# Another order for the opening of a gated attention and expert block: loads in parts, similarity rows once, and new engine lists

## The diff under test

- The expert and fc2 matrices are loaded in four parts each, interleaved, with one semaphore a part; the first `expert_fc2` waits part by part. The fc1 load goes from ScalarE's queue at the norms to SyncE's queue behind the similarity rows of three sequences.
- Each sequence's similarity rows are broadcast once instead of three times (only the two last partitions differ between taps); VectorE and ScalarE copy them for the other taps.
- VectorE weighs all three taps of sequences 0 and 1, GpSimd those of 2 and 3; before, GpSimd did two taps and VectorE one of every sequence. `xattn_first` takes tap by tap, and odd sequences use a bank pair in `psR`.
- Five up tiles enter their scale by a maximum on VectorE in place of squares on ScalarE. The squares of the product of expert and fc2 and its scale move into the first up half; the attention and gate weights' scale moves behind the attentions.
- The lists of ScalarE, VectorE, TensorE and SyncE in the opening are put in another order.

```diff
@@ SyncE
+            def load_first_sims(j):
+                rows = sim_dram[:, T * j:T * j + T]
+                S = S_first[j % 3]
+                sp.dma_start(S[0][0:G * GROUP, :],
+                             rows.rearrange("(a g) t -> a g t", a=1).broadcast_to([GROUP, G, T]))\
+                    .then_inc(sim_first[j], 16)
+                for k, ends in enumerate((slice(0, 2), slice(0, 3, 2), slice(1, 3))):
+                    sp.dma_start(S[k][G * GROUP:, :], rows[ends, :]).then_inc(sim_first[j], 16)
...
-            sp.dma_start(ET, w_expert).then_inc(e_in, 16)
-            sp.dma_start(fc2_raw, w_fc2.rearrange("(m p) h -> p m h", p=P)).then_inc(f2_in, 16)
+            for k in range(LT):
+                sp.dma_start(ET[:, k, :], w_expert[:, k]).then_inc(ef_in[k], 16)
+                sp.dma_start(fc2_raw[:, k, :], w_fc2[P * k:P * k + P, :]).then_inc(ef_in[k], 16)
...
             for j in range(3):
-                load_sims(0, j)
-            sp.wait_ge(t_rdy, G)
-            sp.wait_ge(t_first, 1)
-            load_sims(0, 3)
+                load_first_sims(j)
+            sp.dma_start(fc1_flat, w_fc1.rearrange("p t k -> p (t k)")).then_inc(f1_in, 16)
+            sp.wait_ge(t_first, G)
+            load_first_sims(3)
             for k in range(2):
                 load_up(k)
+            sp.wait_ge(t_rdy, 2 * G)
+            for k in range(2, 4):
+                load_up(k)
             sp.wait_ge(w2_done, LT)
             for k in range(6, 8):
                 load_up(k)
-            sp.wait_ge(t_rdy, 3 * G)
-            sp.wait_ge(t_first, 3)
-            for k in range(2, 4):
-                load_up(k)
@@ GpSimd
-            for j in range(BB):
+            for j in range(2, BB):
                 weigh(0, j)
@@ VectorE
+            def weigh_first(j):
+                dve.wait_ge(s_sem(0, j), sims_loads(0, j))
                 dve.wait_ge(f_rdy, j + 1)
+                for k in range(G):
+                    if k == 1:
+                        dve.tensor_copy(s_of(0, j)[k][0:G * GROUP, :], s_of(0, j)[0][0:G * GROUP, :])
+                        dve.drain()
+                    if k == 2:
+                        dve.wait_ge(s_copied, j + 1)
+                    dve.tensor_tensor(U_first[j][:, k, :], f_b[j][:, k:k + T], s_of(0, j)[k],
+                                      ALU.mult).then_inc(t_first, 1)
+            def up_max(n):
+                it = UP_MAX[n]
+                dve.wait_ge(upraw_in[it // 2], 16)
+                dve.tensor_reduce(um[:, n:n + 1], up_raw(it), AX.XY, ALU.max, apply_absolute_value=True)
...
+            weigh_first(0)
+            weigh_first(1)
...
+            combine(0, 0)
+            norm_scale(WF1, 1)
+            dve.drain().then_inc(scale_rdy, 1)
+            combine(0, 1)
+            fc1_los(0, 2)
+            first_xt_lo(0, 0)
+            first_xt_lo(0, 1)
+            fc1_los(2, LT)
+            combine(0, 2)
+            first_xt_lo(1, 0)
+            first_xt_lo(1, 1)
+            combine(0, 3)
...
+            up_max(0)
+            up_max(1)
+            first_xt_lo(2, 0)
+            first_xt_lo(2, 1)
+            up_max(2)
+            first_xt_lo(3, 0)
+            first_xt_lo(3, 1)
+            up_max(3)
+            up_max(4)
+            up_maxima()
+            lat_lo(0, 0)
@@ ScalarE
             f_rows(0, 0)
+            copy_sims(0, (2,))
             f_rows(0, 1)
+            copy_sims(1, (2,))
             w2_evac(1)
...
+            copy_sims(2, (1, 2))
+            f_rows(0, 2)
+            w2_evac(2)
             act.wait_ge(f1_in, 16)
             act.activation(fc1_junk, fc1_flat, ACT.Square, accum_out=amx[:, WF1:WF1 + 1])
...
+            f_rows(0, 3)
+            copy_sims(3, (1, 2))
...
+            for it in (6, 7, 12, 13, 8):
                 up_square(it)
@@ TensorE
             expert_fc2(0)
             expert_fc2(1)
-            norm_over_rows(WX, 2, 1)
             expert_fc2(2)
             xattn_first(0)
+            xattn_first(1)
+            norm_over_rows(WF1, 1, 2)
             expert_fc2(3)
-            norm_over_rows(WF1, 1, 2)
-            xattn_first(1)
             turn_first(0, 0)
             turn_first(0, 1)
             xattn_first(2)
...
             xattn_first(3)
+            pe.wait_ge(comb, 6)
+            norm_over_rows(WX, 2, 1)
             pe.wait_ge(xt_rdy, 4)
             pe.wait_ge(w2_out, LT)
-            for t in range(2):
+            for t in range(LT):
+                if t == 2:
+                    turn_first(2, 0)
+                    turn_first(2, 1)
+                    pe.wait_ge(comb, 2 * BB)
+                if t == 3:
+                    turn_first(3, 0)
+                    turn_first(3, 1)
                 pe.wait_ge(fc1_rdy, t + 1)
                 tile(slot(t), t, slice(0, PAIR))
```

More of the change, by code:

```diff
@@ L139, in flamingo_block @@
         nmx = sb("nmx", [P, IT], F32)
+        um = sb("um", [P, 5], F32)
         fro = sb("fro", [P, LT + IT], F32)
@@ L166, in flamingo_block @@
         turn_bank = [psP[:, 2, :], psM[:, :]]
-        norm_at = {WX: psP[:, 2, 8:10], WF1: psM[:, 500:501], WUP: psM[:, 0:IT], W2E: psM[:, 501:502],
+        w2_bank = [psS, psR, psS, psS]
+        x_first_bank = [[psP[:, h, :] for h in range(2)], [psR[:, HALF * h:HALF * h + HALF] for h in range(2)]]
+        norm_at = {WX: psP[:, 1, 8:10], WF1: psM[:, 500:501], WUP: psM[:, 0:IT], W2E: psM[:, 501:502],
                    WDN: psP[:, 2, 1:2]}
@@ L175, in flamingo_block @@
         small_in, g_in, gb_in = sem("small_in"), sem("g_in"), sem("gb_in")
-        e_in, f2_in, f1_in = sem("e_in"), sem("f2_in"), sem("f1_in")
+        ef_in = [sem(f"ef_in{k}") for k in range(LT)]
+        f1_in = sem("f1_in")
         upraw_in = [sem(f"upraw_in{k}") for k in range(IT // 2)]
@@ L206, in flamingo_block @@
         f_rdy, t_rdy, f_hi, f_lo_v, f_lo_p = sem("f_rdy"), sem("t_rdy"), sem("f_hi"), sem("f_lo_v"), sem("f_lo_p")
+        s_copied, um_rdy = sem("s_copied"), sem("um_rdy")
         t_first = sem("t_first")
@@ L222, in flamingo_block @@
         EARLY = NSLOT - NR
+        W2_SQUARE = {0: (0, 2), 1: (2, 3), 2: (3, 4)}
+        W2_SUM_T, W2_SCALE_T = 3, 5
+        UP_MAX = (14, 15, 9, 10, 11)
         W2_SPLIT = {8: (0, 1), 9: (1, 2), 12: (2, 3), 13: (3, 4)}
@@ L246, in sims_loads @@
             if isinstance(m, int) and m == 0:
-                return S_IN
+                return 64
             return S_IN * m if j == 0 else S_IN * (G * m - G + j)
@@ L344, in first_up_half @@
                 sp.wait_ge(tr_done, 2 * BB)
+                for c in range(5):
+                    load_dn_first(c)
                 sp.wait_ge(wx_rdy, 1)
                 sp.wait_ge(gate_w_rdy, 1)
-                for c in range(6):
-                    load_dn_first(c)
+                load_dn_first(5)
                 for it in range(IT):
@@ L497, in weigh @@
                 pool.wait_ge(s_sem(m, j), sims_loads(m, j))
-                if first and j >= 2:
+                if first:
                     pool.wait_ge(p_done, 2 * (j - 1))
-                if first:
-                    for n, k in enumerate(T_ORDER[0:2]):
+                    for k in range(G):
+                        if k > 0:
+                            pool.wait_ge(s_copied, 2 + 2 * (j - 2) + k)
                         pool.tensor_tensor(U_first[j % 2][:, k, :], f_b[j % 2][:, k:k + T], s_of(m, j)[k],
-                                           ALU.mult).then_inc(t_rdy, n + 1)
+                                           ALU.mult).then_inc(t_rdy, 2)
                     return
@@ L616, in f_rows @@
                     if j >= 2:
-                        act.wait_ge(t_rdy, G * (j - 1))
-                        act.wait_ge(t_first, j - 1)
+                        act.wait_ge(t_first, G * (j - 1))
                     act.activation(f, home[:, j, :], ACT.Identity, bias=rs_x[:, 1, j:j + 1],
@@ L662, in take_s, with lat_hi @@
                 act.activation(y[:, :], psS[:, :], ACT.Copy, scale=c_s).then_inc(s_evac, 1)
+            def lat_hi(t):
+                act.activation(lat[:, t, 0, :], up_bank[t % NR], ACT.Copy, scale=2.0 ** LAT_SHIFT)\
+                    .then_inc(l_hi, 1)
             def up_half(n, phase_a, first=False):
@@ L669, in up_half @@
                     if t < LT:
-                        act.activation(lat[:, t, 0, :], bank, ACT.Copy, scale=2.0 ** LAT_SHIFT)\
-                            .then_inc(l_hi, 1)
+                        if not (first and t == 0):
+                            lat_hi(t)
                     else:
@@ L694, in up_half @@
                             w2_split_hi(l)
+                        for l in range(*W2_SQUARE.get(t, (0, 0))):
+                            w2_squares(l)
                         for c in DN_SQUARE.get(t, ()):
@@ L759, in down_half, with fc1_his @@
                             .then_inc(out_done, 16)
+            def fc1_his(t0, t1):
+                act.wait_ge(scale_rdy, 1)
+                for t in range(t0, t1):
```

(146 more changed lines are left out.)

## What the kernel has to compute

```python
# 1: a three-tap convolution over the normalised x, each tap weighted by a cosine similarity
sim = stack([cos(e, left(e)), cos(e, e), cos(e, right(e))])      # e = ctx_4096; three rows of 1024 a sequence
x = x + tanh(g_xattn) * einsum(unfold3(layernorm(x)) * repeat(sim, C), w_flat)
# 2: shared expert plus routed experts in a latent space, on layernorm(x)
h = relu(hid @ up_w) ** 2
shared = h @ down_w
routed = ((hid @ fc1_w) @ expert_w) * sum(top2(hid @ gate_w)) @ fc2_w
x = x + tanh(g_ffn) * layernorm(shared + routed)
```

## Where the time went without the edit

| | |
|---|---|
| time, median of 3 | 1007.38 us (1007.09 to 1008.39) |
| time of the profiled execution | 1008.68 us |
| its span | 1006.5 us |
| TensorE busy | 948.0 us (94%) |
| VectorE busy | 484.1 us (48%) |
| ScalarE busy | 323.2 us (32%) |
| GpSimd busy | 324.5 us (32%) |
| mean granted TensorE clock | 0.985 |

### Profiler output for the unedited kernel

How to read it: one execution, slowest core, us unless ns; L and a number is a source line. 1 busy time by engine, 2 the same in 40 slices (tenths; PEclk the granted TensorE clock), 3 DMA queues, 4 the chain that set the end, 5 groups by cost and what they waited for, 6 DMA issues and landing times.

```text
span 1006.5 us, 12367 instructions
## 1 busy us (share of the span) xinstructions
PE 948.0 (94%) x4562; PEld 441.6 (44%) x4562; DVE 484.1 (48%) x845; ACT 323.2 (32%) x441; POOL 324.5 (32%) x149
## 2 busy tenths in 40 slices
PE   2898799969999999999999999999999999999995
PEld 1346544434444444444444444444444444444442
DVE  6366588896466244455574244455574222221112
ACT  2457777553322112233332112233332112211111
POOL 4250224045954233033763333033763200001110
PEclk9899999979999999999999999999999999999998
DMA  8797797323234354423225244422225222200001
GB/s 347 206 312 262 296 384 279 113 80 105 85 96 139 106 180 152 143 90 84 58 93 144 99 160 152 141 92 84 59 90 145 77 94 102 84 1 7 15 21 42
DMA packets 63999, 131.28 MB, mean 130 GB/s; under 512 B 35266, under 2 KB 35394, under 8 KB 62658
## 3 DMA queue, kind: packets, MB, share of 16 engines
q1 hardware_dynamic: 62786, 126.07, 38.7%
q10 hardware_dynamic: 1152, 4.39, 1.2%
HBM read 105.09 MB, written 19.07 MB: 123 GB/s over the span
## 4 chain that ended last, share of the span: by engine, by line
PE 81%; DVE 9%; ACT 2%; DMA 2%; issue 2%; DVEq 2%; POOL 1%; SPq 0%; ACTq 0%; POOLq 0%
PE psS L1328 31%; PE psR L1278 18%; PE psS L1278 16%; PE psR L1338 8%; PE psP L1246 5%; PE psP L1259 2%; DVE ring L1055 1%; DVE s L893 1%; DVE hid L1106 1%; DVE s L897 1%; DMA sim_scratch<-simo 1%; PE psR L1384 1%; DMA sim_side<-sim_scratch 1%; DVEq L1092 1%; ACT hid L765 1%
## 5 line engine op out<-in xcount | busy, mean ns | idle before, releaser
L1328 PE MATMUL psS<-big,hid 128*128 128x512 f16 x1536 | 337.6, 381 | 8.9 <-issue 8.6
L1328 PEld LDWEIGHTS psS<-big,hid 128*128 128x128 f16 x1536 | 150.5, 98 | 191.4 <-issue 11.7
L1278 PE MATMUL psS<-xT,ring 128*128 128x512 f16 (+1 forms) x912 | 191.7, 370 | 3.0 <-DVE xT L1001 1.7
L1278 PE MATMUL psR<-xT,ring 128*128 128x512 f16 (+1 forms) x912 | 190.0, 368 | 0.0
L1278 PEld LDWEIGHTS psS<-xT,ring 128*128 128x128 f16 x912 | 89.8, 99 | 102.5 <-issue 4.8
L1278 PEld LDWEIGHTS psR<-xT,ring 128*128 128x128 f16 x912 | 89.2, 98 | 97.2
L517 POOL TENSOR_TENSOR y<-y,lgb 128x1024 f32<-128x1024 f32 x15 | 39.3, 2617 | 251.7 <-ACT y L655 251.7
L1019 DVE SCALAR_TENSOR_TENSOR y<-psR,rw,y 128x1024 f32<-128x1024 f32 x15 | 19.2, 1282 | 140.6 <-PE psR L1338 140.6
L1338 PE MATMUL psR<-w,lgb 128*128 128x512 f16 x384 | 85.5, 379 | 0.0
L488 POOL TENSOR_TENSOR sides<-scr 128x1024 f32<-128x1024 f32 x12 | 29.3, 2440 | 141.6 <-DMA scr<-in_ctx 141.6
L507 POOL TENSOR_TENSOR ring<-f_buf,ring 128x1024 f32<-128x1024 f32 x18 | 39.2, 2177 | 100.8 <-ACT f_buf L623 68.8
(11 more groups left out here) (196 smaller groups left out, 989.0 us busy)
## 6 DMA issues: line engine op xcount, KB each, us to landing
ring<-pair_scratch SPq DMA_DIRECT2D x60, 512.0 KB, 3.4
ring<-sim_scratch SPq DMA_DIRECT2D x18, 504.0 KB
big<-in_w_up SPq DMA_DIRECT2D x8, 1024.0 KB, 13.7
out_rows<-y SPq DMA_DIRECT2D x15, 512.0 KB, 3.0
hid<-in_w_down SPq DMA_DIRECT2D x14, 512.0 KB, 7.7
big<-in_w_down SPq DMA_DIRECT2D x14, 512.0 KB, 8.2
pair_scratch<-ring SPq DMA_DIRECT2D x12, 512.0 KB, 7.0
sim_side<-sim_scratch SPq DMA_DIRECT2D x11, 504.0 KB
```

What stands on the lines that cost most here:

```text
L1278: mm = pe.matmul(up_bank[t % NR][:, cols], rows[:, a, k, :], xT[:, k, b, cols], start=(k == 0 and a == 0 and b == 0), stop=(k == KB - 1 an ...
L1328: mm = pe.matmul(psS[:, HALF * h:HALF * h + HALF], hT[:, i, a, P * j:P * j + P], dn[:, i, b, HALF * h:HALF * h + HALF], start=(i == 0 and ...
```

## Timing with the edit

Run time went down by 1.5%.

The changed kernel takes 992.21 us, the median of 4 (990.04 to 993.36), against 1007.24 us for the kernel before on the same chip: a ratio of 0.9848, 95% interval 0.9832 to 0.9864, or 15 us (1.5%) less. The profiled execution has a span of 990.8 us. A few executions come out slow as a whole (one of 1026.23 us, with the fc1 load moved back alone, at a granted clock of 0.938); all times and ratios here are of the others.

What follows compares the result with a forecast made beforehand. The prediction took the first 214 us as not bound by TensorE's own work, with VectorE setting the up half's end. Savings of 15 to 17 plus 4 to 6, less 2, about 20 us, gave 987 us, range 979 to 997.

Steps and rivals of the forecast that it cites:

- TensorE is kept fed from the first product on: Opening: first product ends near 20 us, TensorE's list at about 64, fc1 tiles start at 68 to 71; worth 15 to 17.
- A further 4 to 6 us until VectorE enters the up half: Fc1 tiles to up half: five squares moved to VectorE and expert squares into the up half save another 4 to 6 us.
- VectorE sets the end of the up half, so the shift passes through: End of the up half: VectorE is still behind when TensorE runs dry, so the start's shift passes through, less some 2 us.
- The up half takes back "some 2 us": Up half: VectorE now does the expert scale inside it, which costs some 2 us of the start's shift.
- The rival: Opening and up half: VectorE and ScalarE wait on one another, up weights come late; 1012 us, chance of slower 0.03.

## Review

### Why the prediction was right, and where its sum was off

The forecast was 987 us, within 979 to 997; the measured 992.2 us lies 5 us above it, in the stated range, and the ratio's interval lies wholly below 1. It lies outside what the forecast's own terms add up to (17 to 21 us less): the gain was 15 us. Where the lead was won and lost, by one mark after the other of the two traces:

| mark | before, us | after, us | lead, us |
|---|---|---|---|
| first similarity broadcast issued | 31.27 | 26.74 | 4.5 |
| first weighing begins | 41.99 | 31.80 | 10.2 |
| fc1 tiles begin | 85.58 | 69.69 | 15.9 |
| first full up tile on TensorE | 118.60 | 94.22 | 24.4 |
| VectorE's part of fc1 tile 0, its first in the up half | 117.76 | 88.65 | 29.1 |
| VectorE's part of fc1 tile 1 | 119.56 | 97.86 | 21.7 |
| VectorE's part of the first up tile | 127.77 | 110.15 | 17.6 |
| first shared product of the down half | 213.90 | 198.74 | 15.2 |

**The main cause.** The opening waited for the similarity rows, which go through DRAM and were broadcast three times a sequence. One broadcast a sequence made most of the gain: with three broadcasts put back, the copies between taps left out and all else of the change kept, the kernel took 1008.1 us, a ratio of 0.9999 to the kernel before. The size depends on the fc1 load. With three broadcasts and fc1 in front of the similarity stores, as in the old kernel, the ratio was 0.9967; with one broadcast and fc1 in front, 0.9875; with one broadcast and fc1 behind, as changed, 0.9848. In parts of 1007 us, and in this order of steps, that is 3 us for all other parts, 9 us for the single broadcast, and 3 us for fc1's place, the last within the two intervals. Of the 9 us, 6.9 stand already at the start of the fc1 tiles (81.24 us with three against 74.34 with one, fc1 in front in both). Placed behind three broadcasts, fc1 turns from a help into the cause of a 14.5 us wait.

**TensorE is kept fed from the first product on, so that the fc1 tiles start at 68 to 71 us:** 69.69, and by the mechanism that was forecast. From 13.26 us on TensorE ran its list with pauses of 0.2 us at most. But the first product ended at 23.1 and not near 20 us, since it took 9.96 us, as before with all its data in place (9.87), and so the list ended at 66.9 and not near 64 us. The start fell into the forecast range all the same because the last transposed halves came 2.8 us behind the list's end, where the forecast had left 4 to 7 us; that much was luck. Loading expert and fc2 whole again moved the fc1 tiles to 73.39 us and the end of the up half by 2.6 us, so by the trace the four parts are worth some 2 to 3 us; the times alone do not tell this from nothing.

**A further 4 to 6 us until VectorE enters the up half:** by the mark that the forecast named, VectorE's first part in the up half, it was 13.2 us, as the lead there grew from 15.9 to 29.1. Much of that is order only: the scale of the up weights and the first three splits of them, which VectorE did ahead of this mark before, now stand behind it (89.3 to 95.2 us). At VectorE's part of the next tile, where that work is done in both kernels, the lead is 21.7 us, or 5.8 more.

**VectorE sets the end of the up half, so the shift passes through:** it holds for the end, where the first shared product starts 0.1 us behind VectorE's last piece in both kernels (213.79 and 198.64 us). But in the first steps ScalarE set the pace, and VectorE waited 1.5, 1.9 and 1.9 us for it at three tiles in a row. TensorE stood 10.6 us at the sum over partitions for the scale of the expert-fc2 product; with that sum two tiles later it waited 8.0 us there instead, and the first shared product began at 199.07 in place of 198.74 us. TensorE's lead of 24.4 us was never the one that counts.

**The up half takes back "some 2 us" for the scale of the expert-fc2 product: this is the step that failed.** It took 6.5 us of the lead from VectorE's second tile on (21.7 to 15.2), and 13.9 us from the mark that the forecast named. The sum counted VectorE's scale only, and left out that four squares moved from ScalarE's opening into the first steps of the up half, where ScalarE has no pause (90.4 to 110.1 us): each takes 1.06 us and 0.19 us for its read-out, 5.0 us in all. With the squares cut to one column, which took 3.4 us off ScalarE's list, the row sum behind them came at 106.09 in place of 109.88 us, 2.9 us of it due to the squares, the first shared product 2.1 us earlier for the same reason, and the ratio was 0.9813, 3.5 us less, with intervals that still touch. The rest was not isolated: 2.4 us of the lead went between the first up tile and the end. That the total came within 5 us is in part luck: by the forecast's own marks one term gave 13.2 us in place of 4 to 6 and the next took 13.9 in place of 2.

**The rival,** an up half that takes back more than the opening gives because VectorE and ScalarE wait on one another and the up weights come late: VectorE did wait for ScalarE, but the up half took back 6.5 of 21.7 us, and no wait in it is for the up weights.

### What to carry to other kernels

When several rows are broadcast from DRAM to all partitions, broadcast once and copy on an engine: here the copies took 0.7 us on VectorE or 1.05 us on ScalarE, and what the broadcasts held up was worth 9 to 15 us. Before a load is put behind other traffic in a queue, ask what that traffic weighs, since the same place gave some 3 us behind one broadcast a sequence and cost some 3 us behind three, either within or at the edge of the noise. A lead is to be counted at the engines that pace the next stage, not at TensorE, and work that is moved out of a waiting stage into that one takes from the lead: of 3.4 us of squares, 2.9 us reached the next mark and 2.1 us the end of the stage.

### What the runs showed of the hardware

- With three broadcasts a sequence put back, the DMA engines moved 220 GB/s in the 18.5 us in which these were under way (26.5 to 45 us), at a share of 0.81, and 348 GB/s at 0.96 in a later stretch of weight loads (57.5 to 84 us). A load of 2 MB issued behind those broadcasts landed 18.4 us after its issue, against 10.2 us behind one broadcast a sequence.
- A load issued from ScalarE's queue held up stores issued from SyncE's: the first broadcast behind the stores could be issued at 31.30 us with it and at 26.74 us without, 4.6 us for 2 MB. The Trainium skill, DMA: Bandwidth & Descriptors, section "Issuing engines are not separate DMA queues", says that transfers started by different engines run on the same 16 DMA engines and interleave; the trace agrees.
- At the end of the up half VectorE's instructions grow long while GpSimd weighs the next block's rows (191.87 to 200.85 us): the subtraction at L1180, 0.68 us as a rule, takes 2.83 us, and a pair at L1108 takes 4.22 us, where the one before it took 2.48. From VectorE's timeline of the changed kernel:

```profile
187.77 2.48 DVE L1108 SCALAR_TENSOR_TENSOR big<-big,wsc 128x1024 f16<-128x1024 f32 x2 [0.22 <-ACT big L751]
190.17 0.68 DVE L1180 TENSOR_TENSOR hid<-sim_side,hid 128x512 f16<-128x512 f32 x1
...
191.67 4.22 DVE L1108 SCALAR_TENSOR_TENSOR big<-big,wsc 128x1024 f16<-128x1024 f32 x2 [0.22 <-ACT big L751]
195.81 2.83 DVE L1180 TENSOR_TENSOR hid<-sim_side,hid 128x512 f16<-128x512 f32 x1
```

  From that of the kernel before:

```profile
205.03 6.02 DVE L1049 SCALAR_TENSOR_TENSOR big<-big,wsc 128x1024 f16<-128x1024 f32 x2 [0.22 <-ACT big L721]
210.97 2.82 DVE L1106 TENSOR_TENSOR hid<-sim_side,hid 128x512 f16<-128x512 f32 x1
```

  In the changed kernel that adds 1.7 and 2.2 us, about where TensorE waits its 6.6 us. The kernel before shows the same at this place, a pair of 6.02 and a subtraction of 2.82 us beside GpSimd's weighing (204.69 to 213.25 us), so it is not what the change lost. The 9.78 of 10 us that VectorE was busy there before (204 to 214 us), from which the forecast read that VectorE sets this end, are in part such lengthening. The Trainium skill, SBUF — State Buffer, section "SBUF: two separate sides", says that a VectorE instruction with two SBUF inputs and a GpSimd instruction that reads SBUF lock a shared pair of ports against each other for a whole instruction. These rows agree; no run here took GpSimd's work away from that place.
- After TensorE's wait of 10.6 us its next 24 matmuls took 7.32 us where the other up tiles took 5.34; the granted clock was 0.72 on the mean while they ran (110.5 to 117.8 us) and 1.00, its upper level, behind them (117.8 to 128 us).
